# First loads on two queues, the first norm ahead of weight preparation, fused means, and a new order of steps

### Which function is being tuned?

```python
x = hidden                                              # (4, 1024, 128)
x = layernorm(x + L0_attn(x))   # global latent attention (16 heads of 8), then local attention (window 32)
x = layernorm(x + L0_ffn(x))    # 8 experts, the best 2 of each token, GELU
x = layernorm(x + L1_attn(x))   # linear attention, 64 wide
x = layernorm(x + L1_ffn(x))    # depth 2, each layer as below

def rmsnorm(x, w):              # ahead of each of the two attentions of L0_attn
    return x * rsqrt(mean(x * x) + 1e-6) * w

def layer(x):                   # one of the two of L1_ffn
    q, k, v = split(shift_token(x) @ wqkv)              # 8 heads of 64
    q, k = rotary_xpos(l2norm(q) * qs, l2norm(k) * ksc)
    x = x + softmax(8 * q @ look_around(k).T + mask) @ look_around(v) @ wo   # windows of 64
    a, g = split(layernorm(shift_token(x)) @ w1 + b1)
    return x + (a * gelu(g)) @ w2 + b2
```

### What does the change do?

SyncE issues half of the first sequence's loads and half of the first group of weights, ScalarE the other halves, and the clearing write comes behind them. VectorE runs the first part of the first norm before it waits for the weights, and the norm's last product after it has prepared them. In the layer norms, two instructions (scale the sum, add it) become one. The reciprocal of the softmax denominators stands earlier in VectorE's list, between the two products of a rotary step where there is one. RUNS and WARM_TABLE have new numbers: 590 runs where there were 601, and idle products that add up to 1,523 where they added up to 1,506.

```diff
 WARM_TABLE = """
-001000606000000010100000000000010020000012400000151101100000001000040050101004002000000000001010130000000200000200071i41540100030000008001500010012000
...
+20003051610002030000000231111010032310000040000000000000000001002200000000000000000000000140000101000100032100510000ar00a200020170001074102230a0033060
...
 RUNS = """
-240 1 1 1 8 1 3 1 1 2 3 1 2 2 1 1 1 1 2 1 1 2 1 2 10 4 2 1 1 2 1 1 4 2 1 4 1 3 3 1 1 8 3 2 2 1 3 2 3 4 1 10 2 2 3 1 2 1 1 1 3 1 3 2 1 4 3 1 1 2 2 2 1
...
+240 1 5 1 5 1 3 3 3 3 1 1 1 1 1 1 2 2 1 1 2 1 2 1 2 2 3 2 3 1 3 1 1 1 1 2 2 2 2 1 2 2 2 2 1 5 1 2 2 1 3 3 1 5 1 4 1 1 1 1 2 2 2 6 5 4 1 1 3 2 2 1 1 2
...
@@ SyncE
-                            load_x(b)
+                            load_x(b, range(2))
+                            for dst, s in first[HALF_FIRST:]:
+                                sp.dma_start(dst, s).then_inc(sg("weights1"), 16)
                             sp.wait_ge(sg("zeros"), ZEROS)
                             sp.dma_start(x_rows.rearrange("(p t) d -> p t d", t=SLOTS),
                                          Nb[:, 0:1, :].to_broadcast([128, SLOTS, 128])).then_inc(sg("x_zero"), 16)
-                            for dst, s in first:
-                                sp.dma_start(dst, s).then_inc(sg("weights1"), 16)
                             for dst, s in second:
                                 sp.dma_start(dst, s).then_inc(sg("weights2"), 16)
@@ ScalarE
                 def front():
+                    yield front_at(0, "nrm", 0)
+                    src = batch(x_in, 0)
+                    for u in range(2, 4):
+                        for T in range(4):
+                            act.dma_start(Xv[0][32 * u:32 * u + 32, T], src[u, :, T]).then_inc(sg("x_in0"), 16)
+                    for dst, s in first[:HALF_FIRST]:
+                        act.dma_start(dst, s).then_inc(sg("weights1"), 16)
                     act.wait_ge(sg("zeros"), ZEROS)
@@ VectorE, layer_norm (back_norm is changed in the same way)
-                    link(dve.tensor_scalar(st_a[:, 0:NT], st_a[:, 0:NT], -1.0 / D, None, ALU.mult))
-                    link(dve.tensor_tensor(X[:, :, :], R[:, :, :], st_a[:, 0:NT].unsqueeze(2).to_broadcast([128, NT, D]), ALU.add))
+                    link(dve.scalar_tensor_tensor(out=X[:, :, :], in0=st_a[:, 0:NT].unsqueeze(2).to_broadcast([128, NT, D]),
+                                                  scalar=-1.0 / D, in1=R[:, :, :], op0=ALU.mult, op1=ALU.add))
@@ VectorE, front
                     dve.wait_ge(sg("zeros"), ZEROS)
+                    begun = setup(0, 0)
+                    yield next(begun)
+                    second_step = next(begun)
                     dve.wait_ge(sg("weights1"), 16 * len(first))
...
                     dve.sem_inc(freed("w_kv"), 1)
+                    yield second_step
+                    yield from begun
                     for b in range(B):
-                        yield from setup(b, 0)
+                        if b:
+                            yield from setup(b, 0)
@@ VectorE, back
-                def rotary(b, l, i, s):
+                def rotary(b, l, i, s, scores=False):
...
                     dve.tensor_tensor(T1[k % 2][:, hs, :], x, xpos[:, l, i, 0, s:s + 1, :].to_broadcast([128, NH, DH]), ALU.mult)
+                    if scores:
+                        inverted(b, l, i - 2, s)
...
-                def softmax(b, l, t, r):
+                def inverted(b, l, t, r):
                     is_free(dve, b, "fs", l, t, r)
                     ws = slice(4 * r, 4 * r + 4)
-                    link(dve.reciprocal(frd[:, ws], fden[:, ws]))
+                    dve.reciprocal(frd[:, ws], fden[:, ws]).then_inc(sg("inverted"), 1)
+
+                def softmax(b, l, t, r):
+                    k = (b * DEPTH + l) * NT + t
+                    dve.wait_ge(sg("inverted"), 2 * k + 1 + r)
+                    ws = slice(4 * r, 4 * r + 4)
                     dve.tensor_tensor(fP[:, ws], fP[:, ws], frd[:, ws].unsqueeze(2).to_broadcast([128, 4, 128]),
                                       ALU.mult).then_inc(sg("softmax"), 1)
```

More of the change, by code:

```diff
@@ L266 @@
 WARM_TABLE = """
-001000606000000010100000000000010020000012400000151101100000001000040050101004002000000000001010130000000200000200071i41540100030000008001500010012000
-010000202070063006102203020000141031304220000000200000400000000135000000000330000100000025002020000000000003200000000010000000000000000031000220284080
-00100000pe3004207a47252235401700410005001000000000000000000000200100402257k4i2c00913300000g44000000000000090060002100000000200000000000270000201030000
-001030500302000122000000000000000000000400010502000012001310000000004500000621260031000223000000000000000000012000010121200031070010004130000000002026
@@ L271 @@
[L271 to L274, removed]
@@ L275 @@
-000000022011000222200000000000000000000000000004210210004000000000000000000000000040000013402200000000000009300332270322110000300000000000000000135111
-0200100e28a4131230011000100302000300000001000000000000201161000030000101100002220050000300000000000000008250014000002070450000000000400000000000000030
-000000000000300000000600000000000724100202000000000001061000003
+20003051610002030000000231111010032310000040000000000000000001002200000000000000000000000140000101000100032100510000ar00a200020170001074102230a0033060
@@ new lines @@
+00000010000000000000450a5574a9370d23030000000000000000404030000100000000101000000700112000130000001020000000000000000000000000020115001000000210000000
+000011000000050001000000200000000j0009008000000000000010000020000023008421g0i4d00b0105h02gf50300040001a00515000000220210000004300000000000100000000002
+0001031000000003051003000000000100000500000001130420400104000i4010000000000000030000040011000000000000000001023024006053111010022040001073041000100d00
+00000200000000000000010001000000000000200000000300000030000000000000000000400000110b81400000008a008241300000013171000050000401000005022211611100000000
@@ new lines @@
+00021111005141222123n160000021145032029010000002000001000000000200000000004000000000000002000000004000000000300000100000010000000000300005010100000022
+000q40010040000012550000d0000000000000000015000000000094200000721b045001400000470000000000000400700000000000000000000000000002000000000000051000200000
+30000001000005000000004033003303343203080000000000000020000021009u42265000000000000000001001060000000211200000s00341001200a561000603302000000000100020
+400000006000100000000000000004000011000400000002030100101000000000003002020000000100000000051158001000000000400601055240000000000000000000001010002360
@@ L278 @@
+000001480b1a02020200000012000000000000000000000000001010000002000000000000002000000000112010000000100022c000000000000000212000000000000000000110000000
+040300000000030100000000900000100072100040113003000000442300000
 """
@@ L659, in pair_done @@
             return sg("pv"), b * (G_PAIRS - 2 * KV) + pair + 1 - 4 * half - g
+        HALF_FIRST = len(first) // 2
         with nc.Block() as block:
@@ L663, in _, with load_x @@
             def _(sp):
-                def load_x(b):
+                def load_x(b, parts=range(4)):
                     src = batch(x_in, b)
-                    for u in range(4):
+                    for u in parts:
                         for T in range(4):
@@ L1878, in back_norm @@
                     link(dve.tensor_reduce(bs_a[:, :], src, AX, ALU.add))
-                    link(dve.tensor_scalar(bs_a[:, :], bs_a[:, :], -1.0 / D, None, ALU.mult))
-                    ins = dve.tensor_tensor(dst, src, bs_a[:, :].unsqueeze(2).to_broadcast([128, 4, D]), ALU.add)
+                    ins = dve.scalar_tensor_tensor(out=dst, in0=bs_a[:, :].unsqueeze(2).to_broadcast([128, 4, D]),
+                                                   scalar=-1.0 / D, in1=src, op0=ALU.mult, op1=ALU.add)
                     if key is None:
@@ L1990, in attention @@
                             yield back_at(b, *(("s", l, i, 1) if scores else ("k", l, i)))
-                            rotary(b, l, i, 0)
+                            rotary(b, l, i, 0, scores)
                         if scores:
                             yield back_at(b, *(("k", l, i) if fresh else ("o", l, i)))
+                            if not fresh:
+                                inverted(b, l, i - 2, 0)
                             softmax(b, l, i - 2, 0)
@@ L1996, in attention @@
                             yield back_at(b, *(("o", l, i) if out_ else ("t", l, i, 1) if turn else ("v", l, i)))
-                            rotary(b, l, i, 1)
+                            rotary(b, l, i, 1, scores)
                         if scores:
                             yield back_at(b, *(("t", l, i, 1) if turn else ("p", l, i, 0)))
+                            if not fresh:
+                                inverted(b, l, i - 2, 1)
                             softmax(b, l, i - 2, 1)
```

### Where does the old version spend its time?

The page is one execution under the profiler, slowest core; times in us unless marked ns, Lnnn a source line. Parts: engine busy times, 40 slices in busy tenths (PEclk is TensorE's granted clock), DMA queues, the critical chain, the costliest instruction groups (busy, mean ns, idle before and its releaser), DMA issues. The chain is left out here.

```text
span 2544.2 us, 40332 instructions
## 1 busy us (share of the span) xinstructions
PE 1973.9 (78%) x15481; PEld 1212.7 (48%) x15481; DVE 1244.4 (49%) x2360; ACT 1165.7 (46%) x2706; POOL 751.3 (30%) x654
## 2 busy tenths in 40 slices
PE   2885383599968997788988696758988788878886
PEld 1233272445445683434445475524445567545554
DVE  3114203655374534665355532665537634567574
ACT  1652040277733471166843264136664356235463
POOL 0430202173320522054331423035432143033240
PEclk8997596699988998789998898869999999999998
DMA  4000240000000350000000242000000053000000
GB/s 123 1 1 1 90 162 20 5 17 15 5 18 5 107 171 13 9 14 17 6 9 14 73 136 85 5 9 14 18 6 9 6 175 114 5 17 22 13 18 13
DMA packets 52945, 99.23 MB, mean 39 GB/s; under 512 B 11423, under 2 KB 26003, under 8 KB 52627
## 3 DMA queue, kind: packets, MB, share of 16 engines
q1 hardware_dynamic: 48659, 88.26, 11.6%
q0 software_dynamic: 4096, 8.40, 1.0%
HBM read 66.02 MB, written 13.83 MB: 31 GB/s over the span
## 5 line engine op out<-in xcount | busy, mean ns | idle before, releaser
L1296 ACT ACTIVATE front_arena<-PD 128x1024 f32<-128x1024 f32 (+3 forms) x384 | 296.4, 812 | 137.8 <-PE PD L824 136.1
L2130 POOL TENSOR_TENSOR back_arena<-back_arena 128x512 f32<-128x512 f32 x128 | 162.8, 1276 | 556.8 <-DVE back_arena L1944 556.4
L537 PE MATMUL PB<-ident 128*128 128x512 f16 x917 | 254.8, 397 | 48.3 <-ACT back_arena L1463 29.3
L2070 POOL TENSOR_TENSOR front_arena<-front_arena,tri 128x256 f32<-128x256 f32 x256 | 196.6, 781 | 230.3 <-ACT front_arena L1296 229.1
L1437 ACT ACTIVATE back_arena<-PB,fnm 128x128 f32<-128x128 f32 x512 | 180.7, 368 | 124.5 <-DVE fnm L1951 121.2
L1165 PE MATMUL PB<-wqkv,hT 128*128 128x512 f32 x384 | 213.6, 642 | 17.7 <-DVE back_arena L1944 8.4
L2135 POOL TENSOR_TENSOR fy<-fm,minus_half 128x16 f32<-128x16 f32 x64 | 188.5, 2945 | 128.2 <-DVE fm L1967 126.5
L1951 DVE TENSOR_REDUCE fnm<-PB 128x4 f32<-128x512 f32 x128 | 88.3, 690 | 263.1 <-PE PB L1185 255.3
L776 PE MATMUL PH<-front_arena 128*32 128x512 f32 (+3 forms) x1536 | 168.8, 512 | 25.5 <-POOL front_arena L2070 21.6
L537 PEld LDWEIGHTS PB<-ident 128*128 128x128 f16 x917 | 86.6, 101 | 178.4 <-issue 63.8
L537 PE MATMUL PD<-ident 128*128 128x512 f16 x522 | 156.1, 411 | 16.2 <-DVE front_arena L1812 6.2
(11 more groups left out here) (280 smaller groups left out, 3837.3 us busy)
## 6 DMA issues: line engine op xcount, KB each, us to landing
front_arena<-in_W SPq DMA_DIRECT2D x60, 514.0 KB
W<-in_W SPq DMA_DIRECT2D x32, 514.0 KB
back_arena<-back_arena SPq DMA_DIRECT2D x128, 128.0 KB
y_rows<-front_arena SPq DMA_DIRECT2D x20, 256.0 KB, 5.5
front_arena<-x_rows SPq DMA_DIRECT2D x8, 512.0 KB, 4.5
X<-in_L_attn_hidden SPq DMA_DIRECT2D x64, 32.0 KB, 1.8
out_y<-Nb SPq DMA_DIRECT2D x64, 32.0 KB, 1.6
front_arena<-x_rows SPq DMA_DIRECT2D x4, 448.0 KB, 5.4
```

Of the source, the lines that this page charges most:

```text
L537: pe.matmul(bank[:, 0:512].rearrange("p (a b) -> p a b", b=128), ident16[:, :], ident16[:, :].unsqueeze(1).to_broadcast([128, 4, 128]), st ...
L1296: act.activation(pb[:, :, 0:n], p[:, :, 0:n], ACT.Exp, scale=INV_SQRT_HD).then_inc(freed(b, "S", half, g, kc, jp), 1)
L2070: pool.tensor_tensor(pb, pb, tri[:, :].unsqueeze(1).to_broadcast([128, 2, 128]), ALU.mult).then_inc(sg("masked"), 1)
L2130: pool.tensor_tensor(T1[k % 2][:, hs, :], T1[k % 2][:, hs, :], T2[:, hs, :], ALU.add).then_inc(sg("rot"), 1)
```

### What were the times without the change?

| | before |
|---|---|
| median of 3 runs | 2543.92 us (2540.46 to 2545.44) |
| profiled execution, its own time | 2546.01 us |
| its span in the profile | 2544.2 us |
| TensorE busy | 1973.9 us (78%) |
| VectorE busy | 1244.4 us (49%) |
| ScalarE busy | 1165.7 us (46%) |
| GpSimd busy | 751.3 us (30%) |
| mean granted clock of TensorE | 0.892 of full |

### What happened to the run time?

Faster: a run takes 3.0% less time than it did.

The changed kernel takes 2464.5 us (median of 9 runs, 2462.86 to 2488.21), where the kernel before took 2543.6 us beside it: a ratio of 0.9699 (95% interval 0.9674 to 0.9723). The prediction said 2521 us, between 2494 and 2541. The direction was right and the size was not.

What follows compares the result with a forecast made beforehand. One serial chain at the start, with SyncE issuing everything, was taken to bound the kernel there. 2543.9 less 16 (start), 2 (means), 1 (reciprocal) and 4 (order) gave 2521 us, 8 in 10 between 2494 and 2541.

Steps and rivals of the forecast that it cites:

- the move of the reciprocal: In VectorE's softmax work: the reciprocal is only moved, its return bounded by 11.3 us of idle time; counted as 1 us.
- The start: First batch's loads, weights and norm: split issue and earlier norm work finish the last product 16.7 us earlier; counted as 16.
- The fused means: Layer norms of back and front: 36 small instructions go, about 6 us of VectorE time, perhaps 2 us on the path.
- The order: Middle of the kernel: the new order of steps, the open term, gains 4 us with an error of 20 either way.
- The 17 more idle products: On TensorE: idle products from 1,506 to 1,523 cost 6 us, in a kernel that has idle time elsewhere.
- The other side: Middle: VectorE's front work delays attention steps TensorE awaits, losing 25 to 30 us, ending near 2553; slower given 0.08.

### Why was the prediction wrong in size?

**The main cause of the miss: the move of the reciprocal was taken for next to nothing.** The prediction said that the reciprocal "is only moved; the 11.3 us of idle time before it bounds what that can return, and I count 1". In the whole change the move is worth 45 us of the 77. The 1 us was read off the moved instruction, and the gain was in its neighbours. VectorE's second rotary product releases a sum on GpSimd. With the reciprocal and its wait (0.2 us) behind that product, GpSimd's sum (1.27 us) began 0.04 us ahead of VectorE's softmax multiply (the attention weights times that reciprocal), and the multiply was held: 1.78 us where it takes 0.68 to 0.69 unhindered. With the reciprocal moved up, the multiply begins first, and the sum is held instead (1.66 us). Of the 128 multiplies 68 took over 1 us before and 10 after, and VectorE's busy time in them fell from 162.0 to 94.0 us.

Three runs show that this, and not a shorter list of instructions, is the cause. With the reciprocal moved up and nothing else changed, the old kernel took 2512.64 us where 2544.54 stood beside it (ratio 0.9868). With a useless reciprocal of the same size put at the old place in the changed kernel, and the true one left early, the multiply went back from 734 to 1232 ns and the time to 2519.69 us, by ratio 50 us above the changed kernel, where 128 small instructions with their waits of 0.2 us add at most 26. With the reciprocal put back but GpSimd's sum made to wait for the multiply, the multiply took 704 ns in spite of the small instruction in front of it, and the stretch at the end in which the last part of the layers runs alone took 287.0 us, where it took 303.8 with the reciprocal put back and the sum free, and 281.2 in the changed kernel. The whole kernel won back 23 us by holding the sum, about half of what putting the reciprocal back had cost; for the other half the cause is likely but not shown, since holding the sum delays other work of GpSimd too. What the term of 1 us measured depends on what stands beside it: 34 us in the kernel before, 20 us (2.0% saved in all, less 1.2% without the move) on top of the new start and means in the old order, and 45 us of the 77 in the whole change (ratio 0.9874 without the move, 0.9699 with it).

The Trainium skill, page "SBUF — State Buffer", section "Who interferes with whom", states that a VectorE instruction with two SBUF inputs and a GpSimd instruction that reads SBUF share a read interface, and that whoever issues first keeps it for the whole instruction. The traces agree: the multiply (both inputs in SBUF) was held until the sum's end, while the first rotary product, with one input in PSUM, took 0.69 us beside a running sum.

**The start was sized right, and more came with it.** The forecast had the first norm done 16.7 us earlier, by halving the issue of loads and doing the norm's first part beside the weights; its last product begins 16.2 us earlier (12.83 for 29.06). With only the start and the fused means of the change, the kernel takes 0.988 of the time before (0.9837 to 0.9923), 20 to 41 us less, where the forecast for both was 18. In its trace the front's layer norms run 16.2 us earlier at the first and 32.1 at the last, so nothing of the 16 was lost on the way. What won the rest in the middle stays open.

**The fused means do what was said of them.** The fused instruction takes what the second of the two took (1225 ns for 1225 at 128x1024, 687 to 692 for 692 at 128x512), so the small one of about 170 ns is gone, 36 times. No run shows that 2 us of it lie on the path.

**The order: a gain, but not by itself.** The forecast gave the new order 4 us with 20 either way. With the reciprocal at its new place, the new order and idle products are worth 26 us (ratio 0.9699 for 0.9801). With it at the old place they are worth nothing that can be seen (0.9874 for 0.9880, each within some 0.4%). So the order paid only together with the reciprocal's move. What in it pays is not settled. Up to the first layer norm the order of steps is the same in both, and the last product of that norm starts at 244.1 us with the old numbers and 238.5 with the new; only the idle products differ there. The like 5.7 us (242.6 to 236.9) are there with the reciprocal at its old place, where the whole gains nothing. The 17 more idle products, counted as 6 us of TensorE (6.7 by the 0.397 us that one took on average), do not show as a sum: TensorE's busy time fell by 13.4 us.

**The other side** that was feared, front work of VectorE standing ahead of attention and a loss of 25 to 30 us, did not come.

Added one after the other, the parts make up the 77 us: start and means 31, the reciprocal's move 20, the new order and idle products 26, where the forecast had 18, 1 and 4. With the order put in ahead of the move the last two are about 0 and 45, so they can't be parted.

### What carries over to other kernels?

Compare the mean of an instruction with others of its size and kind before a change near it is costed: a two-input VectorE product of 128x512 with a mean of 1266 ns, among others at 690, waited inside its own busy time in 68 of its 128 cases, and no column of idle time showed it. Where VectorE releases work on GpSimd, look at what VectorE does in the next 0.2 us; a small instruction moved ahead of the release can decide which of the two is held for a microsecond, and the one off the path should be the one that waits. A new order of steps has to be judged together with the change of durations that it comes with, since here it was worth nothing without it.

### What did the runs show of the hardware?

- The hold lies within the busy time of the one held: 1.78 us for the multiply instead of 0.69, in the trace one long instruction with no wait before it. It is not a sharing of speed: the sum that began first took its 1.27 us in full.
- A small VectorE instruction was held as well: the clamp of 16 norms (128x16, a scalar operation from SBUF to SBUF) took 0.29 us where it began 0.26 us ahead of a sum's end (2281.40 us in the kernel with the sum held back), and 0.17 us free. Its mean over the kernel went from 209 ns before to 340 after, which gave back 8.3 us of the 68. Two of its 64 took 2.5 us after, each beside two sums, and eight more of 0.4 to 1.3 us ran beside GpSimd's masking products or a memset and no sum. With the reciprocal at its old place the mean was already 296 with the new order (203 with the old), so it is mostly the new order, and not the move, that brings the clamp beside GpSimd's work.
- Issue from two engines runs side by side: eight loads took 3.68 us from SyncE and eight 3.78 us from ScalarE at the same time, where sixteen from SyncE alone took 7.43.
